# Two Mamba layers of a decoder: the sum over states by transposes in PSUM, and a new share of the items' work for TensorE, GpSimd and VectorE

### Which function is being tuned?

```python
def _mamba(h, in_proj_w, conv_w, conv_b, x_proj_w, dt_proj_w, dt_proj_b, A_log, D, out_proj_w):
    x, z = jnp.split(h @ in_proj_w.T, 2, axis=-1)
    xpad = jnp.pad(x, ((0, 0), (D_CONV - 1, 0), (0, 0)))
    xc = conv_b
    for k in range(D_CONV):
        xc = xc + xpad[:, k:k + L, :] * conv_w[:, k]
    xc = jax.nn.silu(xc)
    dt, Bm, Cm = jnp.split(xc @ x_proj_w.T, [DT_RANK, DT_RANK + D_STATE], axis=-1)
    dt = jax.nn.softplus(dt @ dt_proj_w.T + dt_proj_b)
    deltaA = jnp.exp(dt[..., None] * -jnp.exp(A_log))
    deltaBu = (dt * xc)[..., None] * Bm[:, :, None, :]
    def step(hst, inp):
        dA, dBu, Ct = inp
        hst = dA * hst + dBu
        return (hst, jnp.einsum('bdn,bn->bd', hst, Ct))
    _, ys = jax.lax.scan(step, h0, ...)          # over the 512 tokens
    y = (ys.swapaxes(0, 1) + D * xc) * jax.nn.silu(z)
    return y @ out_proj_w.T
```

### What was edited?

- The products with C are added to y by transposes that accumulate: eight matmuls of 128 columns per item, with the product as the loaded operand, in place of two of 512 columns with the identity loaded. y comes out with tokens on the partitions, so z is projected that way too, and the gated y is turned back (`yt`: four transposes by TensorE and a copy by ScalarE) ahead of the output projection. D\*x comes from ScalarE (`dx`). TensorE sums two items behind.
- For one item of eight (unit 5) TensorE makes u\*B, with u turned and diagonals of B made once a sequence by VectorE; it stands in PSUM, and the decays of that item in SBUF (`ad`). GpSimd makes the other seven.
- GpSimd multiplies by C in 12 items of 32 (48 of 128 in a block, 23 before).
- TensorE makes the convolution of all blocks of the later sequences, GpSimd none; eight diagonals of the convolution are made at item 8 and not ahead of the first scan.
- The gate of a channel block stands ahead of the third scan of the next block, not behind its first.
- The order of the preparing work is new.

```diff
--- before.py
+++ after.py
...
 RING_A = 3
+RING_B = 3
 RING_C = 4
 SIX = 6
+FROM_PE = (5,)
+BY_POOL = (5,)
+MORE = (4, 8, 10, 13, 14, 18, 21, 23, 26, 28)
...
+    m.diag_B = {g: m.row[:, g, 0, :, :].rearrange("p a (c t) -> p a c t", c=4) for g in FROM_PE}
+    m.bu = [al([128, 2, T], "bu") for _ in range(RING_B)]
+    m.ad = [al([128, 2, T], "ad")]
...
-    m.y = k.psum[:, 6, :]
+    m.y = k.psum[:, 6, :].rearrange("p (c n) -> p c n", c=4)
...
-FIRST = [("h", 0), ("h", 1)] + [("in", i) for i in range(4)] + [("conv", 3), ("xp", 0)] + [("dt", i) for i in range(4)]
-OPENING = {0: ("z", 0), 1: ("z", 1), 2: ("z", 2), 3: ("z", 3)}
-BEFORE = {2: ("out", 0), 3: ("out", 1), 4: ("out", 2), 5: ("out", 3)}
-AHEAD = {6: ("h", 0), 7: ("h", 1), 8: ("in", 0), 9: ("in", 1), 11: ("in", 2), 12: ("in", 3),
-         14: ("conv", 1), 16: ("conv", 2), 18: ("conv", 3),
-         21: ("xp", 0), 22: ("dt", 0), 23: ("dt", 1), 24: ("dt", 2), 25: ("dt", 3),
-         26: ("z", 0), 28: ("z", 1), 29: ("z", 2), 30: ("z", 3)}
+FIRST = [("h", 0), ("h", 1)] + [("in", i) for i in range(4)] + [("conv", 3), ("xp", 0)] + [("dt", i) for i in range(4)] + [("bt", 0)]
+FIRST_BANKS = (0, 1, 2, 3, 4, 5, 6, 7, 0, 1, 3, 6, 2)
+OPENING = {0: ('z', 0), 1: ('z', 1), 2: ('z', 2)}
+OWN = {3: ('z', 3), 17: ('yt', 0), 18: ('yt', 1), 30: ('yt', 2)}
+BEFORE = {2: ('yt', 3), 4: ('out', 0), 6: ('out', 1), 7: ('out', 2), 11: ('out', 3)}
+AHEAD = {4: ('h', 0), 6: ('h', 1), 9: ('in', 0), 10: ('conv', 0), 12: ('in', 1), 13: ('conv', 1), 14: ('in', 2), 15: ('conv', 2), 16: ('in', 3), 19: ('conv', 3), 22: ('xp', 0), 23: ('z', 1), 24: ('dt', 0), 25: ('dt', 1), 26: ('z', 0), 27: ('dt', 2), 28: ('dt', 3), 29: ('bt', 0), 31: ('z', 2)}
...
 def by_pool(i):
 
-    b, n = i // PER, i % PER
-    return n % UNITS in (2, 5) and (b == B - 1 or n in (2, 5, 18, 21, 26))
+    return from_pe(i) or i % UNITS in BY_POOL or i % PER in MORE
...
+            for j in (1,) if g in FROM_PE else range(2):
...
 def mamba_input(k, m, e, i):
-    s, g = i // UNITS, i % UNITS
+    s, g, n = i // UNITS, i % UNITS, NTH[i]
     if g == 0:
         e.wait_ge(*m.u_in(s))
     if s % 4 == 0:
         e.wait_ge(*m.rows[g](2 * (s // 4) + 1))
-    if i >= 3:
-        e.wait_ge(*m.scan(i - 3))
+    if n >= RING_B:
+        e.wait_ge(*m.scan(FED[n - RING_B]))
     u = m.u[s % 2][:, :].unsqueeze(1).to_broadcast([128, 2, T])
-    e.tensor_tensor(m.bu[i % 3][:, :, :], u, m.row[:, g, 0, :, :], ALU.mult).then_inc(*m.fed.up)
+    e.tensor_tensor(m.bu[n % RING_B][:, :, :], u, m.row[:, g, 0, :, :], ALU.mult).then_inc(*m.fed.up)
+
+
+def mamba_turned_pe(k, m, pe, i):
+
+    s = i // UNITS
+    pe.wait_ge(*m.u_in(s))
+    if i >= RING_A:
+        pe.wait_ge(*mamba_left(m, i - RING_A))
+    for c in range(4):
+        p = turn_in(k, pe, m.a[i % RING_A][:, 0, 128 * c:128 * c + 128], m.u[s % 2][:, 128 * c:128 * c + 128])
+    p.then_inc(*m.turned.up)
+
+
+def mamba_turned_act(k, m, act, s):
+    act.wait_ge(*m.turned(s))
+    act.copy(m.uT[:, :, :], m.a[(UNITS * s + FROM_PE[0]) % RING_A][:, 0, :].rearrange("p (c n) -> p c n", c=4)).then_inc(*m.uT_in.up)
+
+
+def mamba_input_pe(k, m, pe, i):
+
+    s, g = i // UNITS, i % UNITS
+    b, db = s // 4, s % 4
+    if g == FROM_PE[0]:
+        pe.wait_ge(*m.uT_in(s))
+    elif i >= RING_A:
+        pe.wait_ge(*mamba_left(m, i - RING_A))
+    if db == 0:
+        pe.wait_ge(*m.drawn(mamba_use("bt", b, 0)))
+    for j in range(2):
+        for c in range(4):
+            p = pe.matmul(m.a[i % RING_A][:, j, 128 * c:128 * c + 128], m.uT[:, c, :], m.diag_B[g][:, j, c, :], start=True, stop=True)
+    p.then_inc(*m.fed_pe.up)
...
-def mamba_conv_pool(k, m, pool, b, n):
...
+    for a in m.ad:
+        p = pool.memset(a[:, :, 0], 0.0)
+    p.then_inc(*m.zeros.up)
     pool.wait_ge(*m.fed(0))
     mamba_input(k, m, pool, 1)
     for i in range(PER * B):
         b, n = i // PER, i % PER
-        if i + 2 < PER * B:
+        if i + 2 < PER * B and not from_pe(i + 2):
             mamba_input(k, m, pool, i + 2)
         if by_pool(i):
             mamba_met_pool(k, m, pool, i)
-        if b + 1 < B and 9 <= n < 16:
-            mamba_conv_pool(k, m, pool, b + 1, n - 9)
         if i in (1, 2, 3):
             if i == 1:
                 pool.wait_ge(*m.soft(3))
             mamba_dt(k, m, pool, i)
-        if 28 <= n and b + 1 < B:
-            if n == 28:
+        if n == 0 and b:
+            mamba_dt(k, m, pool, 4 * b + 3)
+        if 29 <= n < 32 and b + 1 < B:
+            if n == 29:
                 pool.wait_ge(*m.soft(3 * b + 6))
-            mamba_dt(k, m, pool, 4 * (b + 1) + n - 28)
-        if n % UNITS == 4 and i // UNITS + 1 < 4 * B:
+            mamba_dt(k, m, pool, 4 * (b + 1) + n - 29)
+        if n in (4, 12, 20) or n == 29 and b + 1 < B:
             mamba_u(k, m, pool, i // UNITS + 1)
...
+    elif w == "z":
+        for c in range(4):
+            for f in range(2):
+                p = pe.matmul(bank[:, 128 * c:128 * c + 128], m.hT[:, f, 128 * c:128 * c + 128], m.inw[:, f, T + 128 * j:T + 128 * j + 128],
+                              start=f == 0, stop=f == 1)
+    elif w == "yt":
+        pe.wait_ge(*m.gated(4 * b + j))
+        for c in range(4):
+            p = turn_in(k, pe, bank[:, 128 * c:128 * c + 128], m.yzT[:, c, :])
+    elif w == "bt":
+        pe.wait_ge(*m.drawn(mamba_use("xp", b, 0)))
+        W = R + 32
+        for c in range(4):
+            p = turn_in(k, pe, bank[:, W * c:W * c + W], m.xd[0:W, 128 * c:128 * c + 128])
...
+def mamba_sum_pe(k, m, pe, i):
+
+    s, g = i // UNITS, i % UNITS
+    if g == 0:
+        if s:
+            pe.wait_ge(*m.gated(s - 1))
+        pe.wait_ge(*m.dx_in(s))
+        for c in range(4):
+            p = pe.matmul(m.y[:, c, :], m.dx[:, 128 * c:128 * c + 128], k.ident, start=c == 0, stop=False, is_transpose=True)
+        p.then_inc(*m.direct.up)
+    pe.wait_ge(*mamba_out(m, i))
+    for j in range(2):
+        for c in range(4):
+            p = pe.matmul(m.y[:, c, :], m.ch[i % RING_C][:, j, 128 * c:128 * c + 128], k.ident, start=False,
+                          stop=g == UNITS - 1 and j == 1 and c == 3, is_transpose=True)
+    p.then_inc(*m.summed.up)
 
 
 def mamba_pe(k, m, pe):
@@ -487,22 +553,23 @@
         mamba_item_pe(k, m, pe, w, 0, j)
     pe.wait_ge(*m.drawn(LEAD - 1))
     for i in range(PER * B):
-        s, g = i // UNITS, i % UNITS
+        if (i + 1) % UNITS == FROM_PE[0]:
+            mamba_input_pe(k, m, pe, i + 1)
         for item in mamba_items(i):
             mamba_item_pe(k, m, pe, *item)
-        if g == 0:
-            pe.wait_ge(*(m.gated(s - 1) if s else m.diag(1)))
-            pe.matmul(m.y, m.dg[:, 12 + s % 4, :], m.xc[:, s % SIX, :], start=True, stop=False).then_inc(*m.direct.up)
-        pe.wait_ge(*mamba_out(m, i))
-        for j in range(2):
-            p = pe.matmul(m.y, k.ident, m.ch[i % RING_C][:, j, :], start=False, stop=g == UNITS - 1 and j == 1)
-        p.then_inc(*m.summed.up)
+        if i >= 2:
+            mamba_sum_pe(k, m, pe, i - 2)
+        if (i + 2) % UNITS == FROM_PE[0]:
+            mamba_turned_pe(k, m, pe, i + 2)
+    for i in range(PER * B - 2, PER * B):
+        mamba_sum_pe(k, m, pe, i)
...
+    elif w == "yt":
+        act.copy(m.yz[:, j, :], bank).then_inc(*m.drawn.up)
     else:
-        if s >= SIX:
-            act.wait_ge(*m.gated(s - SIX))
-        act.copy(m.sz[:, s % SIX, :], bank).then_inc(*m.drawn.up)
+        if b:
+            act.wait_ge(*m.gated(4 * (b - 1) + j))
+        act.copy(m.sz[:, j, :], bank).then_inc(*m.drawn.up)
...
+def mamba_direct_act(k, m, act, s):
+
+    act.wait_ge(*m.xc_in(s))
+    if s:
+        act.wait_ge(*m.direct(s - 1))
+    act.activation(m.dx[:, :], m.xc[:, s % SIX, :], ACT.Identity, scale=pv(k, m.L + "D", 4)[:, s % 4:s % 4 + 1]).then_inc(*m.dx_in.up)
...
+    if from_pe(i):
+        e = NTH[i]
+        if e:
+            act.wait_ge(*m.scan(FED_PE[e - 1]))
+        else:
+            act.wait_ge(*m.zeros(2))
+        a = m.ad[0]
+    else:
+        if i >= RING_A:
+            act.wait_ge(*mamba_left(m, i - RING_A))
+        a = m.a[i % RING_A]
+        act.copy(a[:, :, 0], m.zero[:, :])
...
-    for j in range(8):
-        act.activation(m.dg[:, j, :], k.ident, ACT.Identity, scale=cw[:, 4 + j:5 + j])
-    for j in range(4):
-        g = act.activation(m.dg[:, 12 + j, :], k.ident, ACT.Identity, scale=pv(k, L + "D", 4)[:, j:j + 1])
-    g.then_inc(*m.diag.up)
...
+        if i in (8, 9):
+            for j in range(8) if i == 8 else range(4):
+                o, n0 = (m.dg, 4) if i == 8 else (m.dg0, 0)
+                g = act.activation(o[:, j, :], k.ident, ACT.Identity, scale=cw[:, n0 + j:n0 + j + 1])
+            g.then_inc(*m.diag.up)
...
-    dve.tensor_tensor(m.yz[:, db, :], m.y, m.sz[:, s % SIX, :], ALU.mult).then_inc(*m.gated.up)
+    if s:
+        dve.wait_ge(*m.full(mamba_use("yt", (s - 1) // 4, (s - 1) % 4)))
```

(105 more changed lines are left out.)

80 lines of the change are left out of this document (30 added, 50 removed).

### What does the profiler show before the change?

One profiled execution on the slowest core, in us unless ns is written; L12 is line 12 of the kernel. 1 busy time (PEld: TensorE's weight loads), 2 busy tenths in 40 slices (PEclk: granted clock), 3 DMA queues, 4 the chain that ended last, 5 costly groups with the idle time before them and its releaser, 6 DMA issues.

```text
span 2798.8 us, 32693 instructions
## 1 busy us (share of the span) xinstructions
PE 2379.9 (85%) x11300; PEld 1600.5 (57%) x11300; DVE 2118.9 (76%) x3100; ACT 1563.2 (56%) x2734; POOL 1135.3 (41%) x829
## 2 busy tenths in 40 slices
PE   5989896689998798958995798897778987899998
PEld 2333432467776687847884234333333444799998
DVE  5999999699997365538894899999864653577776
ACT  6676574255665455516884866766313444266673
POOL 3889998200000444210221699989601134100004
PEclk9999999899999799979997899999867886799999
DMA  4032040570000000012421330303084231256553
GB/s 178 2 120 92 30 146 0 196 256 1 24 1 1 36 1 31 16 66 95 162 106 53 121 115 7 121 31 102 0 124 103 55 81 58 91 189 224 210 197 95
DMA packets 101607, 247.36 MB, mean 88 GB/s; under 512 B 9285, under 2 KB 65361, under 8 KB 94274
## 3 DMA queue, kind: packets, MB, share of 16 engines
q1 hardware_dynamic: 88530, 222.43, 24.6%
q0 software_dynamic: 5376, 14.70, 1.6%
q10 hardware_dynamic: 7536, 8.13, 1.2%
HBM read 187.96 MB, written 48.81 MB: 85 GB/s over the span
## 4 chain that ended last, share of the span: by engine, by line
PE 42%; DVE 25%; ACT 11%; issue 9%; POOL 9%; DMA 1%; SPq 1%; POOLq 1%; ACTq 1%; DVEq 0%
PE psum L111 7%; DVE psum L758 7%; PE psum L112 7%; PE psum L113 7%; PE psum L498 5%; POOL bu L372 4%; PE psum L118 3%; POOL ch L415 3%; ACT WH L3526 2%; ACT g L3673 2%; DVE ch L775 2%; PE psum L481 2%; DVE ch L758 2%; PE psum L2967 1%; PE psum L2895 1%
## 5 line engine op out<-in xcount | busy, mean ns | idle before, releaser
L372 POOL TENSOR_TENSOR bu<-u,row 128x1024 f32<-128x1024 f32 x254 | 594.8, 2354 | 137.0 <-DVE psum L758 47.5
L498 PE MATMUL psum<-ch,ident 128*128 128x512 f32 x1024 | 513.2, 634 | 114.6 <-DVE ch L775 63.7
L758 DVE TENSOR_TENSOR_SCAN psum<-psum,bu 128x1024 f32<-128x1024 f32 x210 | 479.8, 2285 | 22.1 <-ACT psum L590 21.2
L498 PEld LDWEIGHTS psum<-ch,ident 128*128 128x128 f32 x1024 | 190.4, 198 | 401.6 <-issue 184.1
L590 ACT ACTIVATE psum<-dt,A 128x511 f32<-128x511 f32 x512 | 332.1, 681 | 0.4
L775 DVE TENSOR_TENSOR ch<-psum,row 128x1024 f32<-128x1024 f32 x210 | 256.6, 1222 | 5.7
L3673 ACT ACTIVATE g<-psum,bias 128x256 f32<-128x256 f32 x248 | 101.1, 470 | 133.8 <-PE psum L113 129.6
L3495 POOL DMA_INDIRECT R<-m1res,gi x26 | 26.2, 1006 | 340.3 <-DMA m1res<-ob 324.2
L462 PE MATMUL psum<-hT,inw 128*128 128x512 f32 x256 | 130.0, 637 | 27.9 <-ACT xs L536 20.6
L111 PE MATMUL psum<-WH,hs 128*128 128x256 f32 x496 | 144.8, 292 | 5.0 <-DVE hs L3753 2.2
L111 PE MATMUL psum<-xT,WH 128*128 128x256 f32 x496 | 142.0, 286 | 7.6 <-DVE xT L3716 7.6
(11 more groups left out here) (456 smaller groups left out, 6536.7 us busy)
## 6 DMA issues: line engine op xcount, KB each, us to landing
W<-in_m1W SPq DMA_DIRECT2D x24, 2052.0 KB, 8.5
row<-Ascr SPq DMA_DIRECT2D x64, 512.0 KB, 5.7
row<-Bscr SPq DMA_DIRECT2D x64, 512.0 KB, 5.8
m1buf<-zt SPq DMA_DIRECT2D x8, 2048.0 KB, 17.0
W<-in_m0W SPq DMA_DIRECT2D x16, 1024.0 KB, 5.9
m1res<-ob ACTq DMA_DIRECT2D x23, 256.0 KB, 4.9
m0buf<-zt SPq DMA_DIRECT2D x2, 2064.0 KB, 18.0
xe<-m0buf SPq DMA_DIRECT2D x8, 516.0 KB, 8.0
```

The source lines that it names most:

```text
L372: e.tensor_tensor(m.bu[i % 3][:, :, :], u, m.row[:, g, 0, :, :], ALU.mult).then_inc(*m.fed.up)
L498: p = pe.matmul(m.y, k.ident, m.ch[i % RING_C][:, j, :], start=False, stop=g == UNITS - 1 and j == 1)
L758: dve.tensor_tensor_scan(to, flat, m.bu[i % 3][:, :, :].rearrange("p a n -> p (a n)"), 0.0, ALU.mult, ALU.add).then_inc(*m.scan.up)
```

### What were the times without the change?

| | |
|---|---|
| time, median of 3 runs | 2802.95 us (2801.84 to 2806.08) |
| the profiled execution's own time | 2800.64 us |
| its span | 2798.8 us |
| mean granted clock of TensorE | 0.916 |
| PE (TensorE) busy | 2379.9 us, 85% |
| DVE (VectorE) busy | 2118.9 us, 76% |
| ACT (ScalarE) busy | 1563.2 us, 56% |
| POOL (GpSimd) busy | 1135.3 us, 41% |
| stretch of the first Mamba block's items | 45 to 510 us |
| stretch of the second Mamba block's items | 1555 to 2015 us |

### Did it help?

The kernel needs nearly the same time, 0.4% less.

The changed kernel takes 2796.5 us against 2806.1 us for the one before, both medians of 8 runs: a ratio of 0.996 (95% interval 0.9942 to 0.9977). That is 0.4% faster, some 10 us.

A forecast was written before the change was run, and what follows sets the result against it. VectorE and GpSimd, both at 407 us a stage, were to bound the Mamba stages; with 28 us idle, 435 us, 25 to 30 less. Two stages save 50 to 56 us: 2751 us, 8 times in 10 between 2724 and 2795.

The forecast's parts named there:

- VectorE sets the pace, and its work falls by about 26 us a stage: Mamba stages: VectorE is busiest; 25 products with C leave (30.6 us), four diagonals of B come (4.9), 433.0 to about 407 us.
- Its waits stay at about 28 us a stage: VectorE in each Mamba stage: idle some 32 us before, left at that or a little less, 28 us in the sum.
- TensorE has room and won't set the pace: Mamba stages: with cheaper sums, TensorE has room for transposes and 16 inputs made of small matmuls; it should not set the pace.
- Two equally loaded engines in lockstep limit the stage: VectorE and GpSimd both need 407 us a stage; in lockstep through rings of three and four, both can't be kept full.
- 2 to 3 us given back at the start of a stage: Ahead of a stage's first scan: fewer diagonals there give back 2 to 3 us a stage.
- Turning y back: At the end of a stage: costs about as much as the 2 to 3 us given back at the start.
- The way to the other side: TensorE-fed items: VectorE waiting 4 us on the chain, 16 times a stage, takes back 64 us a stage; kernel near 2875 us.

### Why was the prediction wrong: the work moved as forecast, the waits did not stay?

The forecast was 25 to 30 us less in each of the two Mamba stages and 2751 us in all. Measured: 0.4% faster (ratio 0.996, interval 0.9942 to 0.9977), 2796.5 us against 2806.1. Below, a stretch is the time from a stage's first scan to VectorE's last product with C.

**Main cause.** The gain was turned into waits of VectorE for TensorE, above all through the input that TensorE makes for one item of eight. It needs u turned by four transposes, copied out by ScalarE, and then 16 small matmuls, each step in order behind other work. With this turning left out, the kernel took 0.9853 of the time before (0.9824 to 0.9883), 30 us less than the changed kernel, and the stretches fell from 451.8 and 446.0 us to 435.6 and 430.9: 16.2 and 15.0 us less. The work left out is 16 x (0.60 + 0.59) = 19 us a stage, on two engines of which neither is the busiest. How much of the gain is that work and how much the hand-overs was not separated.

- **VectorE sets the pace, and its work falls by about 26 us a stage.** Right in size: from 432.9 to 409.6 us in the first stretch, 23.3 us less, and 24.1 in the second. But the work didn't count in full. With 20 products a stage handed back from GpSimd to VectorE, VectorE's work grew by 19.8 and 22.6 us and the stretches only by 3.4 and 8.1 us. (This also took 45 us a stretch off GpSimd.) VectorE had by then become an engine that waits for nearly a tenth of its time.
- **Its waits stay at about 28 us a stage.** This is the term of the sum that failed: they came at 42.2 and 40.4 us, from 29.2 and 28.1. In the first stretch the waits for TensorE rose from 12.1 to 25.4 us, those for GpSimd from nothing to 9.8, and those for ScalarE's decays fell from 14.7 to 1.4. With the turning of u left out all waits together were 27.7 us.
- **TensorE has room and won't set the pace.** This is the step behind it. It went by TensorE's load, which did fall (392.8 to 351.1 us of work in the first stretch), and VectorE waited longer for it all the same. Before, TensorE waited 57.8 us for the products that it was to sum, so it was ahead; after, 17.5 us. Its program now had the turning of u in it, behind work that could wait. For item 21 of the third sequence the slot in PSUM was free at 352.60 us, the transposes of u started 4.0 us later, behind a convolution and a sum, and the scan 7.5 us later. ScalarE stood still for 45.5 us of the stretch for these transposes. TensorE also stood 16.1 and 11.3 us for diagonals of B that VectorE makes, 14.0 us for the gated y and 8.3 us for the convolution's diagonals. But these waits stayed when the turning of u was left out (20.4, 9.9, 13.6 and 8.5 us), so they don't explain its 16 us, and in the place of the 11.3 us TensorE had waited 10.3 us before, for a copy of ScalarE. With the convolution's diagonals made earlier the stretches fell by 5.5 and 0.05 us. With some of TensorE's matmuls cut (all but the first term in the gate's projection, the convolution, the projection of dt, B and C, and the output projection) they fell by 14.7 and 12.3 us, and VectorE's waits for GpSimd didn't rise (9.4 us). The Trainium skill, "TensorE: Matmul & The Clock Gate", section "Step-by-step: what each phase is for", says that matmuls stay in program order and only weight loads are pulled ahead. With that rule the trace agrees: TensorE idled 8.27 us ahead of its first convolution at 95.34 us, and a sum placed behind it, whose product GpSimd had ready at 89.5 us, ran at 101.27 us.
- **Two equally loaded engines in lockstep limit the stage.** The load was as forecast (409.6 and 401.7 us in the first stretch), but GpSimd was not the limit. With 52 us less for GpSimd the stretches changed by -6.9 and +2.0 us, and VectorE's wait for its inputs at each new sequence stayed at 2.85 us.
- **2 to 3 us given back at the start of a stage.** Wrong in sign: the first scan came 4.0 us later in the first stage, and from dt to the first scan the second stage took 8.7 us for 4.5. The diagonal of B is made ahead of the first scan and waits 4.7 us for ScalarE. Moving it behind the first item brought the first scan 4.8 us earlier and the fifth item's to the same time (65.99 for 65.97 us), since TensorE's first gate projection waits for that diagonal in either order. Turning y back, put at about as much at the end of a stage, cost 0.6 and 0.8 us.
- **The way to the other side.** It was named: VectorE waiting on the chain of transposes, copy, matmuls and scan. It was priced at 4 us an item, 64 us a stage, as an all-or-nothing case, and left out of the sum. It came at 9.4 and 11.6 us a stage by the waits at the scan itself, and at 16.2 and 15.0 us, 1.0 us an item, by what its removal gave: VectorE's waits for output tiles and for sums fell with it (from 3.4 to 0.6 and from 4.1 to 2.2 us in the first stretch).

The sum of the first stage: 10.3 us less in the stretch, 4.0 us more ahead of it, 0.6 us more behind it (from the last product to the next statistics, 11.8 us for 11.2), so 5.7 us less; the second in the same way 11.8 - 4.2 - 0.8 = 6.8 us. Together 12.5 us, in keeping with the ratio's 0.4%. The one profiled pair shows only 3.2 us of difference in its spans. Its execution of the kernel before was 5.5 us below that kernel's median (2800.64 for 2806.14 us), and the unchanged code behind the second stretch took 792.4 us in it for 783.1 before. In the profiles of six altered kernels the same code took 785.6 to 796.9 us, so it scatters by 11 us; but all seven profiles with the change lie above the one without it. Had all 9 us been lasting, the gain would be some 3 us, outside the interval of 6 to 16 us. Whether a part of them is lasting stays open.

### What carries over to other kernels?

An engine's share of busy time doesn't say whether others wait for it: look in its own waits at whether it waits for the critical engine's results (it is ahead) or for hand-overs placed in front of work that the critical engine needs. A long wait of this kind is still only a suspect: three of the four kinds here stayed, and the time fell when the fourth was removed. When a change gives an in-order engine a new item with a round trip through a second engine, put the round trip into the sum at the wait seen per item plus what stands ahead of it and behind it in the program. And when two engines come to equal load, an experiment that lightens one at a time tells which of them limits, as their load alone does not.

### What did the runs show of the hardware?

- **Accumulating transposes are cheaper than matmuls with the identity.** Eight transposes of 128 columns, adding up in PSUM, took 1.04 us an item where the granted clock was 1.00 (at 432.05 us, say); the two matmuls of 512 columns before took 1.88 us at that clock (at 61.26 us). (A float32 matmul shows as two records, a transpose as one: 1024 records for 128 items against 512.)
- **TensorE's granted clock was low behind its stalls.** The granted clock in the stretch fell from 0.95 to 0.89. In the changed kernel it was 0.53 from 90 to 100 us, where TensorE had stood idle for 8.27 us, and the convolution there took 5.65 us; the one at 108.77 us, at a granted clock of 1.00, took 3.67:

```profile
90.00:100.00 10.00, 4.66 (x7) 2.06 (x8) 9.06 (x6) 6.48 (x19) 10.00 (x6) 0.53 0.01 2
```

```profile
95.34 5.65 PE L516 MATMUL psum<-xs,dg 128*128 128x512 f32 x8 [8.27 <-ACT dg L727]
...
108.77 3.67 PE L516 MATMUL psum<-xs,dg 128*128 128x512 f32 x8
```

  By these two durations the stall cost another 2.0 us behind it, an estimate. The two levels are 1.2 and 2.4 GHz. The gate's projection shows both as well: 3.79 us at the low one (at 60.06 us, granted clock 0.50 from 60 to 64 us) and 1.95 us at the high one (at 65.72 us, granted clock 1.00). The lower clock doesn't account for the longer waits: with some of TensorE's matmuls cut the granted clock in the first stretch went down further, to 0.82, and with the turning of u left out it was 0.88, and the stretch got shorter both times.
